# A graph-attention layer: the first chunk of adj issued beside x and W, the rest behind W

## What was changed

POOL waits for W only ahead of the second piece of super-block 0. Its first two transfers (chunk 0, both halves) go out behind POOL's two memsets, while x, W and a are on their way. The later waits of the loop ask for the same value again.

```diff
@@ -379,9 +379,10 @@
                                         adj_halves[s, half, :, :, 2 * P * d0:2 * P * d0 + w]) \
                         .then_inc(landing(s, d0, half)[0], 16)
 
-
-            pool.wait_ge(w_loaded, 32)
             for d0, doubles in pieces(0):
+                if d0:
+
+                    pool.wait_ge(w_loaded, 32)
                 load(0, d0, doubles)
```

## The program it belongs to

```python
h = x @ W
f1 = h @ a[:64, 0]
f2 = h @ a[64:, 0]
e = leaky_relu(f1[:, None] + f2[None, :], 0.01)
e = where(adj > 0, e, -1e12)
attention = softmax(e, axis=1)
y = x + elu(attention @ h)
out = layernorm(y, axis=-1)          # no scale or shift, eps 1e-5
```

## Baseline

| | us |
|---|---|
| median of 3 runs | 685.99 (685.45 to 688.16) |
| the profiled execution, its own time | 686.93 |
| its span | 685.1 |
| PE busy | 621.2 (91%) |
| DVE busy | 589.9 (86%) |
| ACT busy | 569.3 (83%) |
| POOL busy | 274.5 (40%) |

### Profiler output for the unedited kernel

How to read it: one execution, slowest core, us unless ns; L and a number is a source line. 1 busy time by engine, 2 the same in 40 slices (tenths; PEclk the granted TensorE clock), 3 DMA queues, 4 the chain that set the end, 5 groups by cost and what they waited for, 6 DMA issues and landing times.

```text
span 685.1 us, 23351 instructions
## 1 busy us (share of the span) xinstructions
PE 621.2 (91%) x10470; PEld 614.6 (90%) x10470; DVE 589.9 (86%) x963; ACT 569.3 (83%) x597; POOL 274.5 (40%) x326
## 2 busy tenths in 40 slices
PE   4798769999999999999989999899889999999990
PEld 4698769999999999999989999799889999999990
DVE  3689999789988999999968898688877899798987
ACT  2697758899969996999949999599967999699950
POOL 4199972252334209932316113432126233431032
PEclk9999989999999999999999999999999999999995
DMA  8999999999999999999999999999999999999910
GB/s 167 107 109 109 108 108 97 107 109 108 109 119 109 108 110 118 108 109 110 109 119 108 108 109 117 110 110 109 108 119 108 110 109 107 119 107 107 90 25 18
DMA packets 44775, 72.87 MB, mean 106 GB/s; under 512 B 1664, under 2 KB 17024, under 8 KB 44672
## 3 DMA queue, kind: packets, MB, share of 16 engines
q0 software_dynamic: 40128, 67.11, 98.5%
q1 hardware_dynamic: 2336, 2.36, 1.1%
q10 hardware_dynamic: 2208, 1.87, 1.0%
HBM read 270.57 MB, written 2.10 MB: 398 GB/s over the span
## 4 chain that ended last, share of the span: by engine, by line
PE 62%; DMA 14%; DVE 10%; POOL 6%; issue 5%; ACT 2%; another core or an unknown queue 1%; ACTq 0%; DVEq 0%; POOLq 0%
PE acc L914 48%; DMA marks<-in_adj_dram 13%; PE turned L898 12%; DVE edges L658 3%; DVE edges L652 2%; DVE seen L684 2%; POOL tree L430 1%; POOL tree L432 1%; ACT signs L518 1%; PE acc L851 1%; DMA w_in<-in_L_gnn_W_dram 1%; POOL marks L378 1%; ACT raw L484 1%; POOL tree L410 0%
## 5 line engine op out<-in xcount | busy, mean ns | idle before, releaser
L518 ACT ACTIVATE signs<-f1row,f2huge 128x1024 fp8e4<-128x1024 f32 x512 | 539.3, 1146 | 21.1 <-DVE edges L652 19.3
L914 PE MATMUL acc<-parts,edges 128*128 128x130 f16 x8192 | 512.0, 221 | 6.2 <-DVE edges L652 3.2
L914 PEld LDWEIGHTS acc<-parts,edges 128*128 128x128 fp8e5 x8192 | 479.6, 98 | 7.7 <-DVE f1row L593 4.3
L652 DVE TENSOR_TENSOR edges<-turned,signs 128x512 int32<-128x512 int32 x256 | 175.7, 686 | 59.6 <-PE turned L898 51.8
L684 DVE TENSOR_TENSOR seen<-seen,marks 128x512 int32<-128x512 int32 x256 | 219.1, 856 | 0.3
L898 PE MATMUL turned<-ident,marks 128*128 128x128 bf16 x2048 | 157.4, 220 | 29.6 <-DVE edges L658 15.4
L658 DVE TENSOR_TENSOR edges<-turned,edges 128x512 int32<-128x512 int32 x256 | 174.6, 682 | 0.3
L378 POOL DMA_DIRECT2D marks<-in_adj_dram x76 | 58.4, 771 | 259.3 <-DVE seen L684 223.2
L898 PEld LDWEIGHTS turned<-ident,marks 128*128 128x128 bf16 x2048 | 125.6, 98 | 34.1 <-DVE edges L658 23.0
L484 ACT COPY raw<-acc 128x390 f32<-128x390 f32 (+1 forms) x48 | 18.3, 459 | 60.1 <-PE acc L914 59.2
L259 POOL TENSOR_TENSOR sums<-h,q 128x520 f32<-128x520 f32 (+1 forms) x15 | 17.8, 1189 | 16.2 <-DVE parts L264 16.2
(11 more groups left out here) (111 smaller groups left out, 212.8 us busy)
## 6 DMA issues: line engine op xcount, KB each, us to landing
marks<-in_adj_dram POOLq DMA_DIRECT2D x54, 1024.0 KB, 50.7
marks<-in_adj_dram POOLq DMA_DIRECT2D x18, 512.0 KB, 55.4
x_all<-in_x_dram SPq DMA_DIRECT2D x1, 2048.0 KB, 8.9
out_dram<-dev ACTq DMA_DIRECT2D x7, 256.0 KB, 10.6
marks<-in_adj_dram POOLq DMA_DIRECT2D x4, 256.0 KB, 58.4
out_dram<-dev SPq DMA_DIRECT2D x1, 256.0 KB, 2.6
w_in<-in_L_gnn_W_dram ACTq DMA_DIRECT2D x2, 16.0 KB, 5.4
a_in<-in_L_gnn_a_dram ACTq DMA_DIRECT2D x1, 0.5 KB, 6.8
```

What stands on the lines that cost most here:

```text
L518: nc.scalar.activation(signs8[:, d % 4, :, c], f1row[:, side], ACT.Relu, bias=f2huge[:, 2 * d + c:2 * d + c + 1], scale=HUGE, saturate=Fal ...
L652: nc.vector.tensor_tensor(pos32[:, d % 4], turned32[:, d % 2], signs32[:, d % 4], ALU.bitwise_and) \
L914: last = nc.tensor.matmul(at(kind, k), made[:, d % 4, P * k:P * k + P, c], parts[:, t, kind], start=(d == 0 and c == 0 and k == k0), stop= ...
```

## Forecast, written ahead of the run

The prediction took the adj stream to bound the kernel; 686.0 us less 1.5 us gained at the start, with the compute delay absorbed by waits, gave 684.5 us, range 681.3 to 687.5 us.

## Timing with the edit

| | before | after |
|---|---|---|
| median, us | 686.41 (4 runs, 685.45 to 688.16) | 695.0 (4 runs, 694.26 to 695.87) |
| span of the profiled execution, us | 685.1 | 694.0 |
| PE busy, us | 621.2 | 621.4 |
| DVE busy, us | 589.9 | 589.9 |

A forecast was written before the change was run, and what follows sets the result against it.

The forecast's parts named there:

- The end moves with the stream: Adj stream, 12 to 640 us: the kernel's end moves by what the stream gains, if PE's waits absorb the compute delay.
- What the stream gains at the start, 1.5 us: Hole between x and adj, 8 to 12 us: filling it gains 2.1 us, less 0.6 us for x, so 1.5 us.
- x later by 3 to 5 us, and the compute by 2 to 4 us: From the start through the first super-block: x lands 3 to 5 us later, compute runs 2 to 4 us later.
- the late compute costs nothing: After 200 us: PE's 12.2 us of later waits absorb the compute delay of 2 to 4 us.
- The slower side that the prediction named: Reloads and DVE-bound stretch, 60 to 100 us: late x and W delay compute, holding back reloads; 690 us, chance 0.12.

## Looking back

### Why the prediction was wrong

Predicted were 684.5 us, within 0.5% of before; measured were 695.0 us against 686.4, 8.6 us slower. The main cause: x landed 8 us later, all of the setup with it, and POOL, which issues the reloads of adj from behind its own arithmetic in program order, issued the first two 7.4 and 8.8 us later. The adj stream, which sets the pace, lost 10.1 us between 84 and 120 us, where its queue stood empty twice (3.69 MB written before, 2.60 MB after, at 108 GB/s). With both reloads taken out from behind that arithmetic the changed kernel took 684.35 us, although its first edge matmul came as late (38.67 us against 38.77).

- "The end moves with the stream": right. 10.1 us lost and 1.6 us gained make 8.5 us, against 8.6 us measured, and the stream's last stretch came 8.75 us later. But the stream was not as steady as the prediction read it, with a DMA share above 1.05 from 12 to 640 us: that is an average over long windows, and already before the change the share fell to 0.41 from 108 to 110 us, where the second reload was late.
- What the stream gains at the start, 1.5 us: right for the stream, whose windows from 0 to 84 us give 1.6 us. In the changed kernel it did not reach the end, since the queue ran empty that much sooner. With the reload gaps closed in both kernels the change is worth 1.3 us in the medians (684.35 against 685.64 us), with ranges that overlap. W was not held up; POOL was past its wait for W at 7.64 us in place of 7.83.
- x later by 3 to 5 us, and the compute by 2 to 4 us: too small. x was 8.0 us later and the first edges 7.3 us. x took 16.9 us from issue to landing in place of 8.9 (15.7 and 16.0 us in the two other kernels with the early chunk). From 2 to 6 us the core wrote 275 to 357 GB/s, mostly x; from 8 to 12 us only some 156, x and adj together, and x's last part moved at a fraction of its pace. The delay comes near the whole time that the 4 MB of chunk 0 need at the stream's rate, some 10 us. The Trainium skill says in "DMA: Bandwidth & Descriptors", section "Queues, rings and completion order", that each DMA engine takes turns between the queues that have work, packet by packet. The fall of the rate while x was still under way agrees with that; no run here tells how the turns were shared.
- That the late compute costs nothing, because the 12.2 us of PE's later waits for marks (13.0 us in 8 waits over the span, 1.6 us each on average and not the 2.3 stated) absorb it: this is the step that failed. Those waits absorb a compute that is late behind a stream that runs on. With the reloads moved up this held: without the change PE then waited 12.8 us for marks, with it 4.6 us, and the setup, 7.4 us later, cost nothing that can be seen. But the stream was taken as independent of the compute, and it is not: `marks` holds one super-block, so after its 33.5 MB (at 432 GB/s read 78 us, to about 87 us) everything hangs on POOL's first reload. POOL issues it behind its weighings, which started 7.3 us later with the setup (38.09 in place of 30.79 us) and then ran on to the reload, with one pause of 0.9 us near the start in both kernels. Before the change the first reload went out at 86.03 us, about 1 us in time, and the second at 108.47 us, already late enough to leave a gap of 1.9 us (40 and 72 GB/s from 108 to 112 us, where 108 were to be had). A delay of 7 us had no room there at all. The median of 50.7 us from issue to landing in the profile before says that the queue is deep over most of the span, and nothing of this one place.
- The slower side that the prediction named, a late compute that holds back the reloads, for 690 us, was the right mechanism, at half of its size (4 us in place of 8.6) and with a chance of 0.12. What it did not name is that the reloads stand behind POOL's own arithmetic, so that the delay of the setup passes almost in full into the gaps.

That a late setup alone does it was shown without any early transfer: with TensorE made to wait for adj ahead of turning x, which put that off by 6.1 us, the kernel took 696.2 us, 10.1 us more than before. The gaps explain 6.9 of them. Its stream came to its last stretch 7.5 us later, and its profiled execution took 8.6 us more. The rest of up to 3 us stays open, and so a smaller second cost of a late setup isn't ruled out.

### What to carry to other kernels

A transfer moved up beside others took its bandwidth from them here: a stream that gained 1.6 us held up x by 8 us. So ask first which of the transfers the compute waits for. Where one engine both computes and issues the refills of a buffer, find the first refill after the buffer is full once, and compare its issue with the moment at which the queue runs empty; here this slack of about 1 us, and not the 12.2 us of waits in the profile, said how late the start might be. Windows of 100 us also hid the gap of 1.9 us that stood there before the change; slices of 0.9 us show it. Refills are best issued ahead of arithmetic that nobody needs yet: moving a sum and two weighings behind them gave back 10.7 us here.

### What the runs showed of the hardware that was not expected

VectorE's OR of marks into `seen` mostly takes 0.68 us, but longer beside POOL's larger operations. In the kernel before, the 15 of them beside POOL's weighings, from 52 to 84 us, took 1.07 to 1.57 us each, while VectorE's edge instructions between them stayed at 0.67 to 0.69 us. Beside POOL's sum of h, whose first add from 87.61 us took 4.62 us, two of them took 7.56 us instead of about 1.4:

```profile
88.01 7.56 DVE L684 TENSOR_TENSOR seen<-seen,marks 128x512 int32<-128x512 int32 x2
```

Two more beside the later, smaller steps of the same sum, at 96.69 and 98.49 us, took 0.68 us each. PE stood still from about 90.5 to 96.2 us. Its granted clock was 0.79 from 92 to 94 us and 0.50 (the lower level, 1.2 GHz) from 94 to 100 us, and a group of 32 edge matmuls in that stretch took 3.38 us in place of 1.98. The Trainium skill, "SBUF — State Buffer", section "Who interferes with whom", says that a VectorE instruction with two inputs in SBUF contends with a GpSimd instruction that reads SBUF, and that this contention is an exclusive lock. The lengthening agrees with that: `seen` and `marks` both lie in SBUF, and of the inputs of the edge instructions one, `turned`, does not. In the timelines of all six kernels POOL also stood idle for 8.5 to 9.5 us ahead of its sum of h over the partitions; why was not tried.
